# Parts of q and k laid out by head dimension in DRAM and read back once per part, with new placing tables

## The diff under test

q's parts lie in DRAM as (half, part, dimension, head, position) in place of (part, head and dimension, position). A part is stored with two transfers of q and one of k, and read back with one transfer of q, broadcast to all the products that use it, and one of k for each product. Each part has a semaphore of its own. `qkd` now stores parts 1 and 2; `qks` reads part 1, stores part 3, then reads parts 2 and 3. Waits of the engines that write the parts again name the semaphore of the part. All numbers of the placing tables are new; of these only some are shown.

```diff
--- before.py
+++ after.py
@@ -72,71 +72,71 @@
 PLACE = {
...
-    "qkv": ([-5.238, 3.72], 0),
-    "qk2": ([-3.498, 4.46], 0),
-    "qkd": ([-5.536, 5.834], 0),
-    "qks": ([-2.869, 7.483], 0),
...
-    "wld": ([-8.29, 1.142, 10.702], 0),
...
-    "smax": ([2.042, 5.17, 10.311, 13.684], 0.581),
...
-    "probs": ([7.149, 10.74, 15.002, 18.826], 0.836),
...
+    "qkv": ([-11.96, 4.523], 0),
+    "qk2": ([-2.474, 3.917], 0),
+    "qkd": ([-8.979, 3.456], 0),
+    "qks": ([-5.647, 6.29], 0),
...
+    "wld": ([-10.731, 2.09, 10.7], 0),
...
+    "smax": ([2.238, 4.872, 10.442, 13.8], 0.522),
...
+    "probs": ([7.068, 10.976, 15.207, 18.862], 0.721),
...
-SCAN_LAG = {"diag": -2.946, "dbu": -0.585, "decays": -0.932, "scan": 0, "cmul": 0.689, "sum": 1.886}
+SCAN_LAG = {"diag": -3.401, "dbu": -0.708, "decays": -0.931, "scan": 0, "cmul": 1.018, "sum": 1.804}
 LAG = {
...
@@ -218,7 +218,7 @@
         d_bu = ctx.enter_context(nc.psum_tensor("d_bu", [P, DBU_SLOTS, BANK], F32))
 
 
-        q_dram = nc.dram_tensor("q_parts_dram", (3, D, NT * P), BF16).ap()
+        q_dram = nc.dram_tensor("q_parts_dram", (BATCH // HALF, 3, DH, HEADS, HCOLS), BF16).ap()
         k_dram = nc.dram_tensor("k_parts_dram", (3, GROUPS * DH, NT * P), BF16).ap()
         c_dram = nc.dram_tensor("c_dram", (STATE, NT * P), F32).ap()
         m_dram = nc.dram_tensor("max_dram", (3 * HEADS, NT * P), BF16).ap()
@@ -324,7 +324,8 @@
         alog_ok = sem("a_log_clamped")
         stats_ok, rstd_ok, xln_ok, xb_ok = (sem(n) for n in ("stats_ready", "rstd_ready", "xln_ready", "xb_ready"))
         q1_ok, q2_ok, q3_ok = (sem(n) for n in ("part1_ready", "part2_ready", "part3_ready"))
-        scr_w, st_ok = sem("parts_in_dram"), sem("stack_ready")
+        scr_w = [sem(f"part{i + 1}_in_dram") for i in range(3)]
+        st_ok = sem("stack_ready")
         m_ok, mdram, mrow_ok = sem("max_split"), sem("max_in_dram"), sem("max_rows_ready")
         da_rdy, dbu_ok, scan_ok, cm_ok, ns_ok = (sem(n) for n in ("dA_ready", "dBu_ready", "state_ready", "cs_ready", "summed"))
         z_stats, z_rstd, z_nmr, z_ok = (sem(n) for n in ("z_stats", "z_rstd", "z_nmr", "z_ready"))
@@ -389,22 +390,36 @@
                              .to_broadcast([P, 1, UNITS, SEQ]))\
                   .then_inc(c_ld[n % C_SLOTS], 16)
 
+            def store_part(hf, i):
+
+                for m in range(2):
+                    sp.dma_start(q_dram[hf, i, :, 8 * m:8 * m + 8, :].rearrange("d h t -> h d t"), q_parts[i][:, m, :]).then_inc(scr_w[i], 16)
+                sp.dma_start(k_dram[i, :, hf * BANK:(hf + 1) * BANK], k_parts[i]).then_inc(scr_w[i], 16)
+
+            def load_part(hf, i):
+
+                rows = [s for s in range(len(Q_PARTS)) if Q_PARTS[s] == i]
+                sp.wait_ge(scr_w[i], 16 * 3 * (hf + 1))
+                sp.dma_start(q_st[hf][DH * rows[0]:DH * (rows[-1] + 1), :, :].rearrange("p h t -> p (h t)"),
+                             q_dram[hf, i].rearrange("(s d) h t -> s d (h t)", s=1).to_broadcast([len(rows), DH, HEADS * HCOLS])).then_inc(st_ok, 16)
+                for s in range(len(K_PARTS)):
+                    if K_PARTS[s] == i:
+                        sp.dma_start(k_st[DH * s:DH * (s + 1), :, hf * BANK:(hf + 1) * BANK],
+                                     k_dram[i, :, hf * BANK:(hf + 1) * BANK].rearrange("(g d) t -> d g t", d=DH)).then_inc(st_ok, 16)
+
             for step in order_of("sp"):
                 kind, *a = step
                 if kind == "qkd":
 
-                    hc = slice(a[0] * BANK, (a[0] + 1) * BANK)
-                    for i, ready in enumerate((q1_ok, q2_ok, q3_ok)):
+                    for i, ready in enumerate((q1_ok, q2_ok)):
                         sp.wait_ge(ready, 3 * (a[0] + 1))
-                        sp.dma_start(q_dram[i, :, hc].rearrange("(m p) t -> p m t", m=2), q_parts[i][:, :, :]).then_inc(scr_w, 16)
-                        sp.dma_start(k_dram[i, :, hc], k_parts[i]).then_inc(scr_w, 16)
+                        store_part(a[0], i)
                 if kind == "qks":
-                    hc = slice(a[0] * BANK, (a[0] + 1) * BANK)
-                    sp.wait_ge(scr_w, 16 * 6 * (a[0] + 1))
-                    for s in range(len(Q_PARTS)):
-                        rows = slice(DH * s, DH * (s + 1))
-                        sp.dma_start(q_st[a[0]][rows, :, :], q_dram[Q_PARTS[s], :, hc].rearrange("(h d) t -> d h t", d=DH)).then_inc(st_ok, 16)
-                        sp.dma_start(k_st[rows, :, hc], k_dram[K_PARTS[s], :, hc].rearrange("(g d) t -> d g t", d=DH)).then_inc(st_ok, 16)
+                    load_part(a[0], 0)
+                    sp.wait_ge(q3_ok, 3 * (a[0] + 1))
+                    store_part(a[0], 2)
+                    load_part(a[0], 1)
+                    load_part(a[0], 2)
                 if kind == "maxT":
                     b = a[0]
                     bc = slice(b * SEQ, (b + 1) * SEQ)
@@ -473,7 +488,7 @@
                     g.tensor_tensor(rstd[:, ts], nmr[:, ts], half_neg[:, ts], ALU.pow).then_inc(rstd_ok, 1)
                 if kind == "qk2":
                     if a[0] == 1:
-                        pool.wait_ge(scr_w, 16 * 6)
+                        pool.wait_ge(scr_w[2], 16 * 3)
                     for i in range(3):
 
                         n = 3 * a[0] + i
@@ -604,7 +619,7 @@
 
                         b = bank(("q", hf, i) if i < 2 else ("k", hf))
                         if hf == 1 and i == 0:
-                            act.wait_ge(scr_w, 16 * 6)
+                            act.wait_ge(scr_w[0], 16 * 3)
                         if i < 2:
                             s.activation(q_parts[0][:, i, :], b[:, :], ACT.Copy).then_inc(q1_ok, 1)
                         else:
@@ -615,6 +630,8 @@
                                  b[:, 0:256].rearrange("p (tg d) -> p tg d", d=DH), ACT.Copy).then_inc(freed["act"], 1)
                 if kind == "qk2":
                     hf = a[0]
+                    if hf == 1:
+                        act.wait_ge(scr_w[1], 16 * 3)
                     for i in range(3):
                         act.wait_ge(*emptied(("q", hf, i) if i < 2 else ("k", hf)))
                         if i < 2:
@@ -684,7 +701,8 @@
                     if b >= 1 and g == 0:
                         act.wait_ge(filled, fill_no[("pv", b - 1, 1)] + 1)
                     if b == 0 and g == 2:
-                        act.wait_ge(scr_w, 16 * 12)
+                        for stored_part in scr_w:
+                            act.wait_ge(stored_part, 16 * 6)
                     for i in range(len(BLOCKS)):
                         s.activation(pt[:, 3 * g + i, :], bank(("p", b, g, i))[:, :], ACT.Exp, scale=0.25).then_inc(freed["act"], 1)
                 if kind == "pv":
@@ -1123,7 +1141,7 @@
                     b, c = a
                     if c == 0:
                         pe.wait_ge(ld_g, 80)
-                        pe.wait_ge(st_ok, 16 * 12 * (b // 2 + 1))
+                        pe.wait_ge(st_ok, 16 * 9 * (b // 2 + 1))
                     for i in range(3):
                         q, h, nh = MAX_BANKS[3 * c + i]
                         bk = bank(("s", b, 3 * c + i))
```

More of the change, by code:

```diff
@@ L74 @@
 PLACE = {
[L75 to L80, removed]
-    "qkv": ([-5.238, 3.72], 0),
-    "qk2": ([-3.498, 4.46], 0),
-    "qkd": ([-5.536, 5.834], 0),
-    "qks": ([-2.869, 7.483], 0),
-    "dtw": ([3.685, 3.738, 6.946, 10.702], 0),
-    "dtl": ([-11.781, 4.936, 10.034, 11.581], 0),
@@ L87 @@
-    "dtu": ([-7.746, 5.406, 9.41, 12.37], 0),
-    "dT": ([-2.224, 7.404, 14.727, 17.428], 0),
-    "xb": ([4.466, 11.626, 14.23, 16.637], 0),
-    "wld": ([-8.29, 1.142, 10.702], 0),
[L91 to L94, removed]
-    "smax": ([2.042, 5.17, 10.311, 13.684], 0.581),
-    "msplit": ([4.856, 8.383, 12.484, 17.145], 0),
-    "maxT": ([4.391, 8.955, 12.929, 17.468], 0),
-    "mrow": ([3.506, 10.2, 12.344, 18.195], 0),
@@ L118 @@
-    "ffE": ([21.522, 21.945, 26.729, 27.162, 34.224, 36.002, 46.08, 81.548], 0),
-    "aneg": ([-21.518], 0),
+    "conv": ([-61.554, -0.75, -0.727, 0.707], 0),
+    "ln1": ([-38.007, -20.79], 0),
+    "ln1x": ([-27.608, -4.646], 0),
+    "xproj": ([-16.321, 2.291, 6.088, 10.075], 0),
+    "xT": ([-18.315, -1.082], 0),
+    "dt": ([-14.674, 2.5, 5.955, 9.985], 0),
+    "qkv": ([-11.96, 4.523], 0),
+    "qk2": ([-2.474, 3.917], 0),
+    "qkd": ([-8.979, 3.456], 0),
+    "qks": ([-5.647, 6.29], 0),
@@ new lines @@
+    "dtw": ([-11.122, 2.464, 8.692, 9.376], 0),
+    "dtl": ([-12.766, 3.344, 10.175, 13.734], 0),
+    "dtu": ([-20.482, 5.429, 10.147, 14.058], 0),
+    "dT": ([-11.581, 6.804, 13.993, 17.729], 0),
+    "xb": ([3.427, 4.638, 8.354, 20.497], 0),
+    "wld": ([-10.731, 2.09, 10.7], 0),
+    "wsum": ([0.713, 7.315, 13.214], 0),
+    "wq": ([1.342, 8.694, 12.999], 0.296),
+    "alpha": ([13.862], 0),
+    "alpha2": ([16.964], 0),
+    "smax": ([2.238, 4.872, 10.442, 13.8], 0.522),
+    "msplit": ([4.524, 8.843, 12.723, 16.867], 0),
@@ new lines @@
```

(42 more changed lines are left out.)

## The program it belongs to

```python
x = x + attn(layernorm(x))           # 16 heads, 4 groups of k and v, head dimension 16, window 128
x = x + mamba(ctx, layernorm(x))     # conv, softplus, scan over 16 states, times silu(z)
x = x + ffn(layernorm(x))            # x and h rounded to 8 bits, weights to -1, 0, 1; hidden 1024

scores = jnp.einsum('btgqd,bsgd->bgqts', Q, K) / jnp.sqrt(jnp.float32(D))
scores = jnp.where(allowed[None, None, None], scores, NEG_INF)
att = jnp.einsum('bgqts,bsgd->btgqd', softmax(scores), V)
```

## The kernel as it stood

| | |
|---|---|
| time, median of 3 runs | 298.34 us (295.71 to 299.68) |
| profiled execution: time, span | 298.04 us, 296.1 us |
| mean granted TensorE clock | 0.953 |
| TensorE matmuls busy | 253.2 us (86%) |
| VectorE busy | 215.9 us (73%) |
| ScalarE busy | 201.1 us (68%) |
| GpSimd busy | 167.7 us (57%) |
| bytes moved by DMA | 23.16 MB in 20425 packets, 19375 of them under 2 KB |

### Profiler output for the unedited kernel

The page is one execution under the profiler, slowest core; times in us unless marked ns, Lnnn a source line. Parts: engine busy times, 40 slices in busy tenths (PEclk is TensorE's granted clock), DMA queues, the critical chain, the costliest instruction groups (busy, mean ns, idle before and its releaser), DMA issues.

```text
span 296.1 us, 4476 instructions
## 1 busy us (share of the span) xinstructions
PE 253.2 (86%) x1486; PEld 182.3 (62%) x1490; DVE 215.9 (73%) x397; ACT 201.1 (68%) x366; POOL 167.7 (57%) x185
## 2 busy tenths in 40 slices
PE   7589787499999999898999998898899959875645
PEld 7465675286677775576587765476748847574223
DVE  0235559258669883998899779789848897897980
ACT  2057799045485798579807996899589578936861
POOL 2020839307784982495819821969399668981420
PEclk9699999699999999999999999999999999979975
DMA  6906799706016999230301011101130203000001
GB/s 231 326 3 130 255 123 107 108 2 215 0 35 216 130 119 165 57 127 1 92 25 57 16 51 28 57 15 35 55 79 13 72 1 101 8 0 18 20 0 37
DMA packets 20425, 23.16 MB, mean 78 GB/s; under 512 B 1895, under 2 KB 19375, under 8 KB 20015
## 3 DMA queue, kind: packets, MB, share of 16 engines
q1 hardware_dynamic: 19388, 21.05, 32.5%
q10 hardware_dynamic: 1014, 1.83, 1.7%
HBM read 19.69 MB, written 3.18 MB: 77 GB/s over the span
## 4 chain that ended last, share of the span: by engine, by line
PE 61%; ACT 17%; DVE 10%; issue 8%; DMA 2%; SPq 0%; DVEq 0%; ACTq 0%
PE ring L1004 35%; PE d_bu L1004 15%; PE y_acc L1042 6%; ACT q_part L754 3%; ACT d_a L591 3%; ACT pt L689 3%; DVE s_t L902 2%; DMA pt<-in_convw 2%; PE ring L1237 2%; ACT q_half L748 1%; DVE ff_hmax L981 1%; ACT L591 1%; ACT L666 1%; DVE q_half L970 1%; DVE q_half L975 1%
## 5 line engine op out<-in xcount | busy, mean ns | idle before, releaser
L502 POOL TENSOR_TENSOR s_t<-s_t,c_sb 128x512 f32<-128x512 f32 x64 | 80.8, 1285 | 32.4 <-DVE s_t L902 32.3
L902 DVE TENSOR_TENSOR_SCAN s_t<-d_a,d_bu 128x512 f32<-128x512 f32 x64 | 74.3, 1204 | 7.5 <-ACT d_a L591 4.4
L1004 PE MATMUL d_bu<-diag,dtuT 128*128 128x256 f32 x256 | 61.7, 382 | 3.5 <-DVE s_t L902 2.9
L591 ACT ACTIVATE d_a<-dt_sb,a_neg 128x255 f32<-128x255 f32 x128 | 54.2, 505 | 0.1
L1004 PEld LDWEIGHTS d_bu<-diag,dtuT 128*128 128x128 f32 x256 | 46.5, 190 | 11.8 <-DVE s_t L902 4.0
L1004 PE MATMUL ring<-msk 128*128 128x512 bf16 x96 | 37.2, 387 | 8.2 <-issue 6.7
L866 DVE TENSOR_REDUCE m_neg<-ring 128x2 f32<-128x512 f32 (+1 forms) x48 | 30.1, 681 | 13.1 <-PE ring L1004 13.1
L1042 PE MATMUL y_acc<-id_f,s_t 128*128 128x128 f32 x256 | 34.9, 282 | 0.0
L1042 PEld LDWEIGHTS y_acc<-id_f,s_t 128*128 128x128 f32 x256 | 30.9, 147 | 4.1 <-issue 1.2
L689 ACT ACTIVATE pt<-ring 128x512 f32<-128x512 f32 x48 | 25.1, 602 | 7.8 <-PE ring L1004 7.7
L492 POOL TENSOR_SCALAR_AFFINE_SELECT diag<-bT 128x512 f32<-128x512 f32 x32 | 20.6, 647 | 3.2 <-ACT bT L636 3.2
(11 more groups left out here) (158 smaller groups left out, 456.1 us busy)
## 6 DMA issues: line engine op xcount, KB each, us to landing
c_sb<-c_dram SPq DMA_DIRECT2D x32, 256.0 KB, 3.9
q_half<-q_parts_dram SPq DMA_DIRECT2D x12, 256.0 KB, 10.1
q_parts_dram<-q_part SPq DMA_DIRECT2D x6, 256.0 KB, 3.9
x_sb<-in_x SPq DMA_DIRECT2D x2, 512.0 KB, 11.5
wtmp<-in_w1T SPq DMA_DIRECT2D x1, 1024.0 KB, 5.4
wtmp<-in_w2T SPq DMA_DIRECT2D x1, 1024.0 KB, 4.8
wtmp<-in_w3T SPq DMA_DIRECT2D x1, 1024.0 KB, 7.1
out_dram<-x SPq DMA_DIRECT2D x8, 128.0 KB, 1.7
```

The lines of the kernel that those rows point to most:

```text
L502: g.tensor_tensor(s_t[:, i % STATE_SLOTS, :], s_t[:, i % STATE_SLOTS, :], c_sb[:, n % C_SLOTS, :], ALU.mult).then_inc(cm_ok, 1)
L591: s.activation(d_a[:, i % 4, j * SEQ + 1:(j + 1) * SEQ], dt_sb[:, k, b * SEQ + 1:(b + 1) * SEQ], ACT.Exp, scale=a_neg[:, k * STATE + row + ...
L902: v.tensor_tensor_scan(s_t[:, i % STATE_SLOTS, :], d_a[:, i % 4, :], d_bu[:, i % DBU_SLOTS, :], 0.0, ALU.mult, ALU.add).then_inc(scan_ok, 1)
L1004: return nc.tensor.matmul(o, w, m, start=first, stop=last)
```

## Timing with the edit

Run time went up by 6.7%.

The changed kernel takes 318.59 us (median of 4 runs, 315.13 to 319.38) against 298.03 us before: a ratio of 1.067, 95% interval 1.056 to 1.078, so about 21 us slower.

A forecast was written before the change was run, and what follows sets the result against it. The prediction took TensorE as the bound, waiting once for the loads of the stacked parts; removing that wait gave 298.34 - 6.48 = 291.9 us, said as 292 us, between 284 and 300.

The forecast's parts named there:

- TensorE's 6.48 us wait is the end of the loads of the stacked parts: Before batch 0's score matmuls, TensorE's stand from 49.73 to 56.21 us was put down to the last q loads landing.
- rows of 16 KB in place of 1 KB pieces come nearer to the rate of a weight load: In q's loads, longer rows should approach 1 MB in 5.4 us, twice the old 96 KB a microsecond.
- the store of part 1 lands in 3.9 us and its load starts at about 32 us: In the first half, part 1's store, issued at 28.2 us, lets its load start 4 us earlier than 36.2 us.
- the whole wait goes and its 6.48 us are kept: Before the first scores, loads end before 49.73 us; with TensorE busy 86% of the span, 6.48 us is mostly kept.
- the earlier start: For the loads of q's stacked parts, starting part 1 sooner was claimed to save about 4 us alone.
- the new tables can't be costed and only widen the range: The new placing tables reorder every engine; they got no cost of their own, only a wider range.
- The way to the other side: Before the scores, loads land as late as before and the order adds 6.48 us: 304.8 us; slower by over 2%: 0.10.

## Afterwards

### Why the prediction was wrong

The main cause: the two broadcast loads of q ran on few DMA engines, and TensorE waited for them, and for what was queued behind them. The changed kernel took 318.6 us, 298.0 us before; its wait before the first scores was 22.98 us, 6.48 us before, and a second wait of 9.6 us was new. While the load with three copies as its outermost dimension ran, at most 3.0 of 16 engines were busy, at 55 GB/s; with the three copies loaded one by one, the load with two copies had 2.1 engines at 46 GB/s; before the change the same bytes came with 18.7 packets in flight (a busy share of 1.17) at 108 GB/s. With both loads issued copy by copy, 16 rows of 16 KB each, and all else as changed, the kernel took 289.3 us in place of 318.6 us. The Trainium skill, "DMA: Bandwidth & Descriptors", section "Rules for kernel authors", says that a leading broadcast of c copies confines a DMA to at most c engines; these traces agree, with 3.0 and 2.1.

- *That TensorE's 6.48 us wait is the end of the loads of the stacked parts*: right. It stayed the wait to watch: 6.48 us before, 22.98 us changed, 9.36 us with part 1 alone issued copy by copy, 3.83 us with both.
- *That rows of 16 KB in place of 1 KB pieces come nearer to the rate of a weight load (1 MB in 5.4 us, twice the rate of the old loads)*: this step failed, and it decided the sign. It costed a transfer by the length of its pieces and by a weight load that kept the engines busy, and did not ask how the new access pattern is shared out. The change made the pieces longer and the engines fewer. Nor did the length help much where the engines were busy: with each copy loaded by itself, while the three loads of part 1 ran, the share was 1.07 and the rate 127 GB/s, much nearer to the 108 GB/s of the 1 KB pieces than to the 194 GB/s of the weight load (1 MB in 5.4 us). What held the rate there no run shows.
- *That the store of part 1 lands in 3.9 us and its load starts at about 32 us*: too early. The load was issued at 36.08 us, no earlier than the loads of before (36.2 us). The stores of parts 1 and 2 stand in one step, so SyncE was busy with part 2 until 33.3 us, and it then waited until 36.08 us for the stores of part 1, issued from 27.78 us, right behind a 1 MB weight load (27.39 us). So they took over 6 us to land and not 3.9 us. With the loads issued copy by copy the first went out at 35.0 us.
- *That the whole wait goes and its 6.48 us are kept*: also not in the mended kernel, the changed one with each copy loaded by itself. There the scores start at 54.71 us against 56.21 us before, and 3.83 us of the wait are left; the 8.8 us gained (298.1 to 289.3 us) are not the 6.48 us of the sum. 2.9 us of them come with the new tables alone (298.1 to 295.3 us). The other 5.9 us (295.3 to 289.3 us) stand beside 6.84 us less of this wait (10.67 to 3.83 us), so that a shorter wait is mostly kept was right. Almost all of it came from the earlier start: under the same tables the loads of the old kind went out from 41.28 us and the scores began 20.4 us later, at 61.63 us, and the loads copy by copy went out from 34.99 us and the scores began 19.7 us later.
- *That the new tables can't be costed and only widen the range*: put into the kernel before with nothing else, they made 298.1 us into 295.3 us, although the wait before the first scores grew to 10.67 us. The loss is none of theirs.
- *The way to the other side, broadcast loads that land as late as before and one more wait of 6.48 us brought by the new order, 304.8 us*: a second wait did come, but not from the order, and both sizes were too small. The first scores began 17 us later than before, and the added wait was 9.6 us. It came from what is queued behind a slow load: the third part's store of the second half, issued 3.8 us after a three-copy load (110.01 against 106.23 us), took 20.06 us, and with it ScalarE and TensorE stood. With the three-copy load taken away, this wait of TensorE was gone.

The Trainium skill, "DMA: Bandwidth & Descriptors", section "Queues, rings and completion order", says that each engine consumes its descriptors in ring order; the 20.06 us of a store of 64 KB behind a load on three engines are in line with that, though no row names the engine of a packet. That a broadcast is not slow in itself is seen in the loads of C for the scan, also broadcasts, but to 128 rows outermost: 256 KB land in 3.9 us before the change and 4.1 us in the mended kernel.

### What to carry to other kernels

Before merging several DMAs into one broadcast, look at the outermost dimension of the new access pattern and read the DMA busy share: here 0.19 and 0.13 of 16 engines were three and two engines. One load per copy with 16 rows outermost cost three more issues per half, about half a microsecond each, and saved 29 us. A slow transfer is also paid for by whatever is queued behind it, so look for the wait at a store or a load that has nothing to do with it. And do not price a load by another one with long rows: here 16 KB rows ran at 127 GB/s with the engines busy, 1 KB pieces at 108 GB/s, and what the new transfers gained came almost all from their earlier start.

### What was not expected of the hardware

SyncE's own issue of a k load stood for 11.1 us while both broadcast loads were under way, where such an issue takes 0.4 us; the rows of that line in the changed kernel (duration ns min/median/max):

```profile
L407 SPq DMA_DIRECT2D k_st<-k_parts_dram x12: 418/426/11119, 36.9 to 130.5; - x12
```

With part 1 issued copy by copy the two issues behind the two-copy load took 0.99 us together. What held the issue is open. Open too is why only one engine was busy at the end of the first half's loads (0.06 of 16, 66 to 73 us) where the last broadcast had two copies. And the TensorE clock: the granted clock is 0.50 in the long waits (66 to 73 us in the changed kernel, 56 to 58 us with part 1 alone issued copy by copy), the lower of the two levels, 1.2 GHz, after the matmuls had stopped; in the 3.83 us wait of the mended kernel the mean from 50.9 to 54.7 us is 0.84.
